# First expert stage and the linear-attention layer run as one stage

### What is the reference?

```python
# layer 0, feed-forward: 8 experts in 4 groups of 2, one group per token
w = (macro_full[:, :, None] * micro_full).reshape(T, NUM_EXPERTS)
gate = jax.nn.silu(jnp.einsum('td,edf->tef', xf, gate_w))
up = jnp.einsum('td,edf->tef', xf, up_w)
out = jnp.einsum('te,tef,efd->td', w, gate * up, down_w)
...
# layer 1, attention: 16 heads of 8
qkv = layernorm(x) @ w_qkv + b_qkv
q = jax.nn.elu(q) + 1.0
k = jax.nn.elu(k) + 1.0
kv = jnp.einsum('bhnd,bhne->bhde', k, v)
out = jnp.einsum('bhnd,bhde->bhne', q, kv)
z = 1.0 / (jnp.einsum('bhnd,bhd->bhn', q, k.sum(axis=2)) + 1e-08)
out = (out * z[..., None]) @ w_proj + b_proj
...
# layer 1, feed-forward: top 1 of 8 experts with a capacity of 512 tokens, silently dropping the rest
```

### What does the change do?

The two stages become one, with a list of steps per engine that is written out: `g0_t`, `g0_up`, `g0_d`, `g0_p` and `g0_f` are a slot's turn, up and gate product, down product, scatter and fetch; the number of a slot or batch is counted from its place in the list. Slots are no longer sorted by group but by the batch that fills them: `tables0` works out, from the running counts that layer 0 leaves after each batch, in which order the slots fill. A batch's `l1_get` waits until 2(b+1)+3 slots have been scattered (at most 19). Silu becomes x/2 (1 + tanh(x/2)), with the half in the gate weights; the copy of the turned slot and the first half of the combine go to ACT. ELU's minimum moves from POOL to ACT, and its maximum into the adding instruction of DVE. A slot's token numbers are read with one instruction: unfilled rows hold 65536, written with the zeros. The weights of layer 1's experts are loaded after the 19th down product. The regions of `xs` are zeroed in 54 pieces instead of 76.

```diff
-STEPS1 = [
...
+SLOTS = {0: 19, 3: 23}
...
+ORDER1 = sequences({
+    "PE": """
+        g0_t*2 g0_up*2 g0_d g0_t*2 g0_d g0_up*2 g0_d g0_t g0_up g0_t*2 g0_d g0_up g0_d g0_up g0_d g0_t g0_up g0_d*2 g0_t l1a_n g0_t g0_up g0_t
+        l1_kv l1_q g0_d g0_up l1_st l1a_n g0_t g0_up g0_d l1_q l1_o g0_up l1_tr l1_kv g0_d l1_pj g0_t l1_st l1a_n g0_d g0_up l1_q g0_t l1_o
+        l1f_n g0_d g0_up l1_kv l1t_r g0_t l1_tr l1a_n l1t_c g0_t l1_pj g0_d g0_up l1_st l1_q l1f_n g0_d l1_o l1_kv l1_tr l1t_r g0_t g0_up
+        g0_t*2 l1_pj l1t_c l1a_n l1_st g0_d l1_q g0_up l1f_n l1_o g0_d l1_kv l1_tr l1t_r g0_up l1_pj l1a_n l1t_c g0_d g0_up l1_q l1_st l1_kv
+        l1_o l1f_n g0_d l1t_r l1_tr l1_pj l1a_n l1t_c l1_st l1_q l1_o l1_kv l1_tr l1f_n l1t_r l1_st l1_pj l1t_c l1a_n l1_o l1_q l1_kv l1_tr
+        l1f_n l1t_r l1_pj l1t_c l1_st l1_o l1f_n l1t_r l1_tr l1_pj l1t_c l1f_n l1t_r l1t_c
+    """,
+    "DVE": """
+        g0_up*2 g0_d*2 g0_up*2 g0_d f2_on g0_up g0_d*2 g0_up*2 l1_add l1a_s g0_d g0_up g0_d*2 g0_up l1_add l1_kv l1a_s l1_qf l1_kf g0_up l1_st
+        g0_d g0_up g0_d l1_add l1_o l1a_s g0_up l1_kv l1_qf l1_kf l1_pj l1f_s g0_d*2 l1_st g0_up l1_o l1_add l1_qf l1a_s g0_d g0_up l1_kv
+        l1t_r l1t_m l1_kf l1t_w l1t_e l1t_c l1_pj l1f_s g0_d l1_add g0_up l1a_s l1_st l1t_i l1_o g0_d l1_kv l1t_r l1t_m l1_qf l1_kf l1t_w
+        g0_up l1_pj l1f_s l1t_e l1t_c l1t_i l1_st l1_add g0_d l1a_s g0_up l1_o g0_d l1_kv l1t_r l1t_m l1t_w l1_qf l1_kf g0_up l1_add l1_pj
+        l1a_s l1t_e l1t_c l1f_s g0_up l1_st g0_d l1t_i l1_kv l1_o l1t_r l1t_m l1t_w l1_qf l1_pj l1_kf g0_d l1f_s l1t_e l1t_c l1_st l1t_i l1_o
+        l1_kv l1_add l1a_s l1_qf l1_kf l1t_r l1t_m l1t_w l1_st l1_pj l1f_s l1t_e l1t_c l1t_i l1_o l1_kv l1t_r l1t_m l1_pj l1f_s l1_qf l1_kf
+        l1t_w l1t_e l1t_c l1_st l1t_i l1_o l1t_r l1t_m l1_pj l1f_s l1t_w l1t_e l1t_c l1t_i l1t_r l1t_m l1t_w l1t_e l1t_c l1t_i
+    """,
+    "ACT": """
+        g0_t*2 g0_up*2 g0_d g0_t*2 g0_d g0_up*2 g0_d g0_t*2 g0_up g0_d g0_t g0_d g0_up*2 g0_t g0_d g0_up g0_d l1a_y g0_d g0_t*2 l1a_n g0_up
+        l1_q l1_qe l1_ke g0_d g0_up l1a_y g0_t*2 l1a_n g0_up g0_d l1_q g0_up l1_qe l1_tr l1a_y l1_ke g0_t l1a_n g0_d*2 g0_up l1f_y l1_q l1f_n
...
+        l1f_n l1_tr l1t_w l1f_y l1f_n l1t_w
+    """,
+    "POOL": """
+        g0_p*5 l1a_s g0_p*3 l1a_s g0_p l1a_y*2 l1a_s g0_p*2 l1f_s g0_p l1a_s g0_p l1f_s l1a_s l1a_y g0_p*2 l1t_x l1f_s l1a_y*2 l1a_s g0_p*2
+        l1t_x l1f_s l1a_s l1a_y l1t_x g0_p*2 l1f_s l1t_x l1a_s l1f_s l1a_y*2 l1t_x l1f_s l1t_x l1f_s l1t_x*2
+    """,
+    "SP": """
+        g0_f*4 f2 g0_f*4 l1_get g0_f*4 l1_get*2 g0_f*4 l1_get*2 g0_f*3 l1_get*2 w1*7 l1_get w1*9
+    """,
+})
...
+            def g0_turn(s):
+                e.wait_ge(gx[s % 4], 16 * (s // 4 + 1))
+                e.wait_ge(sem["gT"], s)
+                for v in range(2):
+                    m = PE.transpose(ps[:, 6, 128 * v:128 * v + 128], xst0[s % 4][:, v, 0:128], ident)
+                m.then_inc(sem["turned"], 1)
+
+            def g0_up(s):
+                wt_ = wts0[s % 4]
+                e.wait_ge(sem["gT"], s + 1)
+                e.wait_ge(gw[s % 4], 16 * (s // 4 + 1))
+                for k in range(2):
+                    u, n, p = unit(("g0_up", s), k)
+                    e.wait_ge(drained[u], n)
+                    for jj in range(2):
+                        j = 2 * k + jj
+                        PE.matmul(p[:, 256 * jj:256 * jj + 256], wt_[:, 128 * j:128 * j + 128], xsT0[s % 2], start=True, stop=True)
+                        m = PE.matmul(p[:, 512 + 256 * jj:768 + 256 * jj], wt_[:, 512 + 128 * j:640 + 128 * j], xsT0[s % 2],
+                                      start=True, stop=True)
+                    m.then_inc(filled[u], 1)
+
+            def g0_down(s):
+                wt_, h = wts0[s % 4], hts0[s % 2]
+                for k in range(2):
+                    e.wait_ge(drained_of(("g0_up", s), k), after(("g0_up", s), k))
+                e.wait_ge(sem["g_y"], s)
+                for v in range(2):
+                    for j in range(4):
+                        at = 256 * v + 128 * (j // 2)
+                        m = PE.matmul(ps[:, 7, at:at + 128], h[:, j, 128 * v:128 * v + 128], wt_[:, 1024 + 128 * j:1152 + 128 * j],
+                                      start=(j % 2 == 0), stop=(j % 2 == 1), skip_group_check=True)
+                m.then_inc(sem["g_down"], 1)
...
+            def tables0():
...
+                flat = spare[0][:, 0:NB * 16]
+                cmp = flat.rearrange("p (n k) -> p n k", n=NB)
+                big = spare[0][:, 0:NS * NB].rearrange("p (s n) -> p s n", s=NS)
+                own.end(V.tensor_tensor(out=big, in0=bc(sl, 2, [128, NS, NB]), in1=bc(end, 1, [128, NS, NB]), op=ALU.is_ge))
+                own.end(V.tensor_tensor(out=big, in0=big, in1=bc(step, 1, [128, NS, NB]), op=ALU.mult))
+                own.end(V.tensor_reduce(out=at, in_=big, axis=AX.X, op=ALU.add))
+                three = flat[:, 0:3 * NS].rearrange("p (s n) -> p s n", s=NS)
...
+                V.tensor_scalar(out=row_at[:, 1, 0:NS], in0=es, scalar1=128.0, scalar2=None, op0=ALU.mult).then_inc(sem["tab"], 1)
...
-                            e.wait_ge(sem["g_act"], 2 * s + k + 1)
-                            V.tensor_tensor(out=hv, in0=p[:, 512:1024], in1=hv, op=ALU.mult).then_inc(drained[u], 1)
...
+            def g0_up(s):
+                for k in range(2):
+                    u, n, p = unit(("g0_up", s), k)
+                    hv = hts0[s % 2][:, 2 * k:2 * k + 2, :].rearrange("p j t -> p (j t)")
+                    e.wait_ge(sem["g_act"], 2 * s + k + 1)
+                    own.end(V.scalar_tensor_tensor(out=hv, in0=hv, scalar=1.0, in1=p[:, 0:512], op0=ALU.add, op1=ALU.mult))
                     settled()
+                    V.tensor_tensor(out=hv, in0=p[:, 512:1024], in1=hv, op=ALU.mult).then_inc(drained[u], 1)
+
+            def g0_down(s):
+                y, x_ = ysb0[s % 4], xst0[s % 4]
+                e.wait_ge(sem["g_half"], s + 1)
+                for v in range(2):
+                    m = V.scalar_tensor_tensor(out=y[:, v, :], in0=ps[:, 7, 256 * v + 128:256 * v + 256], scalar=x_[:, v, 130:131],
+                                               in1=y[:, v, :], op0=ALU.mult, op1=ALU.add)
+                m.then_inc(sem["g_y"], 1)
+                V.tensor_tensor(out=toku[:, s % 4, :], in0=x_[:, :, IDC], in1=w("trow")[:, 2 * (s % 4):2 * (s % 4) + 2],
+                                op=ALU.min).then_inc(sem["g_tok"], 1)
...
-                elif name == "l1_qe":
-                    e.wait_ge(drained_of(("l1_q", b)), after(("l1_q", b)))
-                    if b > 0:
-                        e.wait_ge(sem["q1_on"], b)
-                    settled()
-                    own.end(V.tensor_scalar(out=kf[:, :], in0=q1[i], scalar1=0.0, scalar2=None, op0=ALU.max))
                 elif name == "l1_qf":
-                    e.wait_ge(sem["elu_exp"], 2 * b + 1)
-                    settled()
-                    V.tensor_tensor(out=q1[i], in0=rr[0][:, :], in1=kf[:, :], op=ALU.add).then_inc(sem["q1_on"], 1)
+                    e.wait_ge(sem["q1_exp"], b + 1)
+                    V.scalar_tensor_tensor(out=q1[i], in0=q1[i], scalar=0.0, in1=rr[0][:, :], op0=ALU.max,
+                                           op1=ALU.add).then_inc(sem["q1_on"], 1)
...
-                elif name == "l1_ke":
-                    e.wait_ge(drained_of(("l1_kv", b)), after(("l1_kv", b)))
-                    if b > 0:
-                        e.wait_ge(sem["k1_on"], b)
-                    own.end(V.tensor_scalar(out=op_[0].rearrange("p g q -> p (g q)"), in0=kk, scalar1=0.0, scalar2=None, op0=ALU.max))
                 elif name == "l1_kf":
-                    e.wait_ge(sem["elu_exp"], 2 * b + 2)
-                    settled()
-                    V.tensor_tensor(out=kk, in0=rr[1][:, :], in1=op_[0].rearrange("p g q -> p (g q)"), op=ALU.add).then_inc(sem["k1_on"], 1)
+                    e.wait_ge(sem["k1_exp"], b + 1)
+                    V.scalar_tensor_tensor(out=kk, in0=kk, scalar=0.0, in1=rr[1][:, :], op0=ALU.max, op1=ALU.add).then_inc(sem["k1_on"], 1)
...
-                    for t in range(4):
-                        m = V.tensor_tensor(out=tc4[:, t, :].rearrange("p (h e) -> p h e", h=H), in0=pv[:, t, 0:128].rearrange("p (h e) -> p h e", h=H),
-                                            in1=bc(rd[:, t, :], 2, [128, H, 8]), op=ALU.mult)
-                    m.then_inc(drained[u], 1)
+                    V.tensor_tensor(out=tc4[:, :, :].rearrange("p t (h e) -> p t h e", h=H), in0=pv[:, :, 0:128].rearrange("p t (h e) -> p t h e", h=H),
+                                    in1=bc(rd, 3, [128, 4, H, 8]), op=ALU.mult).then_inc(drained[u], 1)
...
+                e.wait_ge(sem["turned"], s + 1)
+                A.copy(xsT0[s % 2], ps[:, 6, 0:256]).then_inc(sem["gT"], 1)
+
+            def g0_up(s):
+                if s > 1:
+                    e.wait_ge(sem["g_down"], s - 1)
+                for k in range(2):
```

(178 more changed lines are left out.)

243 lines of the change are left out of this document (100 added, 143 removed), and 4 rows, old and new, of the table SEMS.

### What did one profiled run look like?

How to read it: one execution, slowest core, us unless ns; L and a number is a source line. 1 busy time by engine, 2 the same in 40 slices (tenths; PEclk the granted TensorE clock), 3 DMA queues, 4 the chain that set the end, 5 groups by cost and what they waited for, 6 DMA issues and landing times.

```text
span 1432.3 us, 39482 instructions
## 1 busy us (share of the span) xinstructions
PE 1099.4 (77%) x16860; PEld 814.9 (57%) x16860; DVE 834.6 (58%) x2486; ACT 544.6 (38%) x919; POOL 484.7 (34%) x555
## 2 busy tenths in 40 slices
PE   5899938992766398376788888889888887762996
PEld 3677727992655266253455565656565564442885
DVE  6577744654877311525857768585858675733343
ACT  3223102221542132141456373737465553450442
POOL 3123331332767300424131324324231403022576
PEclk9999969996987599577899999999999999776998
DMA  9940033653200241211112021222121100103685
GB/s 375 397 180 18 19 112 105 198 160 114 89 15 23 62 95 47 66 51 52 50 45 61 12 69 52 56 58 63 51 62 48 46 22 11 53 20 102 150 212 112
DMA packets 89204, 126.46 MB, mean 88 GB/s; under 512 B 14914, under 2 KB 67396, under 8 KB 88612
## 3 DMA queue, kind: packets, MB, share of 16 engines
q1 hardware_dynamic: 72868, 107.79, 24.0%
q0 software_dynamic: 11936, 14.04, 4.4%
q10 hardware_dynamic: 4224, 2.10, 0.5%
HBM read 53.10 MB, written 44.83 MB: 68 GB/s over the span
## 4 chain that ended last, share of the span: by engine, by line
PE 26%; DVE 19%; ACT 8%; DMA 3%; POOL 3%; issue 3%; SPq 2%; POOLq 0%; DVEq 0%; ACTq 0%
DVE mx L1497 9%; ACT MW L1710 4%; PE ps L791 2%; PE ps L713 2%; PE ps L965 2%; PE ps L699 2%; PE ps L805 2%; DVE mx L1488 2%; PE ps L908 2%; PE ps L899 2%; PE ps L821 1%; PE ps L900 1%; DMA MW<-l_moe_dram 1%; DVE X L1028 1%; DVE bst L1000 1%
## 5 line engine op out<-in xcount | busy, mean ns | idle before, releaser
L1497 DVE TENSOR_REDUCE mx<-ps 128x2 f32<-128x1024 f32 (+3 forms) x176 | 188.5, 1120 | 33.2 <-PE ps L938 33.1
L1710 ACT ACTIVATE MW<-ps 128x1024 f32<-128x1024 f32 x160 | 154.6, 1028 | 74.9 <-PE ps L950 74.4
L1830 POOL DMA_INDIRECT xs<-xr,sidu x96 | 95.4, 994 | 141.9 <-DVE sidu L1158 104.2
L1773 POOL TENSOR_SCALAR rst<-bmv 128x4 f32<-128x4 f32 x64 | 15.6, 243 | 246.2 <-DVE bmv L1003 241.1
L713 PE MATMUL ps<-tmpA,MW 128*128 128x256 f32 x336 | 92.7, 392 | 6.9 <-DMA MW<-l_moe_dram 3.5
L965 PE MATMUL ps<-MW,Vp 128*16 128x128 f32 x2560 | 87.8, 279 | 3.6 <-ACT MW L1710 3.5
L531 PE MATMUL ps<-W,xr 128*128 128x128 f32 x192 | 38.3, 335 | 64.5 <-DVE xr L1013 35.3
L1858 POOL DMA_INDIRECT out_dram<-qf,toku x46 | 71.5, 1554 | 42.7 <-DVE toku L1320 34.5
L699 PE MATMUL ps<-MW 128*128 128x128 f32 x672 | 82.0, 275 | 3.0 <-DVE qf L1305 1.5
L699 PEld LDWEIGHTS ps<-MW 128*128 128x128 f32 x672 | 78.5, 192 | 3.4 <-issue 3.3
L938 PE MATMUL ps<-K,Q 64*128 64x512 bf16 (+3 forms) x512 | 62.8, 319 | 22.2 <-DVE mx L1497 15.3
(11 more groups left out here) (319 smaller groups left out, 2537.9 us busy)
## 6 DMA issues: line engine op xcount, KB each, us to landing
xs<-hb SPq DMA_DIRECT2D x66, 384.0 KB, 4.2
MW<-l_moe_dram SPq DMA_DIRECT2D x19, 768.0 KB, 5.5
MW<-l_moe_dram SPq DMA_DIRECT2D x23, 578.0 KB, 5.1
Q<-spl SPq DMA_DIRECT2D x48, 128.0 KB
K<-spl SPq DMA_DIRECT2D x48, 128.0 KB
Q<-spm SPq DMA_DIRECT2D x48, 128.0 KB
K<-spm SPq DMA_DIRECT2D x48, 128.0 KB
tmpA<-xs SPq DMA_DIRECT2D x42, 132.0 KB, 2.2
```

Of the source, the lines that this page charges most:

```text
L1497: V.tensor_reduce(out=mx[1][:, :, s0:s0 + ns, t], in_=p.rearrange("p (e n) -> p e n", e=2)[:, :, 0:ns * nk].rearrange("p e (s k) -> p e s ...
L1710: A.activation(P3[k % 2][:, 1024 * half:1024 * half + 1024], p, ACT.Exp).then_inc(drained[u], 1)
L1830: G.indirect_dma_start(out=xs[L], out_offset=bass.IndirectOffsetOnAxis(ap=sidu[:, 4 * b + t:4 * b + t + 1], axis=0), in_=src[:, t, 0:128 i ...
```

### How long did it take before?

| | before |
|---|---|
| time, median of 3 | 1473.27 us |
| span of the profiled execution | 1432.3 us |
| its own time | not recorded apart from the three timed runs |
| PE busy | 1099.4 us (77%) |
| DVE busy | 834.6 us (58%) |
| ACT busy | 544.6 us (38%) |
| POOL busy | 484.7 us (34%) |
| first expert slot is turned on PE | 216.2 us |
| last scatter of layer 1 issued | 490.8 us |

### What happened to the run time?

New time over old: 0.9834, so faster.

The changed kernel takes 1447.62 us, the median of 4 runs (1445.91 to 1450.0), against 1471.97 us (1469.35 to 1473.92, 4 runs) before. The ratio is 0.9834, with a 95% interval of 0.9807 to 0.986.

A forecast was written before the change was run, and what follows sets the result against it. DVE was taken to bound the merged stage: 166 us at 78% take 213, plus 12 for the last batch, 225 in all, ending 50 us earlier. Fixed orders and weight loads cut this to 45, giving 1428 us, range 1408 to 1454.

The forecast's parts named there:

- The expert stage runs at TensorE's pace, the attention stage at nobody's: Expert stage: TensorE busy 98.28 of 100 us; attention stage: in 130 us DVE busy 101.10, PE 85.28, none sets the pace.
- The dead time between the two goes: Between expert and attention stages: 18 us with 3.36 us of PE work; one stage can fill the other's gaps.
- DVE's work falls to about 166 us: Merged stage: about 166 us of DVE's 174 stay, with tanh passes added and copy, combine, ELU, index and division work removed.
- 178 us of PE, as the attention's matmuls run at a fuller clock: Merged stage: PE keeps 98 us for slots and some 80 us of attention, 178 in all.
- The 98 us taken for the slots: Expert slots: PE work of 98 us, kept unchanged because the merge moves no matmul.
- DVE at 78% takes 213 us, and the last batch 12 more: 225 us in all: Merged stage: 166 us of DVE work at its attention-stage rate, plus the last batch's chain after slot 19.
- The longer slot table hides under the scatters: Before the first slot: the longer table costs no time, hidden under scatters that land before the first fetch.
- It would be slower if tanh and exp needed different tables: ACT: some 40 table changes at 1283 ns each, plus stalls, would give near 1485 us; chance of slower 0.05.
- 45 us less in all: Whole kernel: 50 us less, a few lost to fixed orders and seven weight loads ahead of the last fetch.
- 50 were forecast: Merged stage: 225 us from the first slot at 216, ending at 441 where it was 491.

### Why was the prediction right in its direction and too large in size?

The forecast was 1428 us; it came to 1447.6, in the range of 1408 to 1454, with 24 of the 45 us. The main cause of the outcome: most of the gain comes from things that need no overlap. With all slots first and the attention behind them, no overlap at all, the kernel took 1454.9 us, 17 of the 24 us (ratio 0.9881 against 0.9834). The overlap itself, for which the forecast was made, is worth 7 us by the times and 9.3 us by the traces. So a kernel without any of it would have missed the range by only 1 us: that the time fell into the range says little for the mechanism.

- *The expert stage runs at TensorE's pace, the attention stage at nobody's.* Held. In a trace that spans 1470.7 us PE is busy 107.6 of 114.8 us in the slots and 93.4 of 156.4 us in the attention, DVE 111.2.
- *The dead time between the two goes.* Held, and it was undersold: it stood in the forecast as a gap to fill, not as a gain that any order would bring. From the last slot's scatter to the first batch added 13.1 us pass in the kernel before. Scatters land and POOL closes the stage until 339.8 us, 5.5 of them; the weights of layer 2's feed-forward, loaded only then, are there at 343.4, and DVE, idle for 10.65 us till then, converts them and clears buffers for 4 more. With the slots first and this border put back the kernel took 1467.6 us (on another chip, where the kernel before took 1473.2), without it 1454.9. The trace shows 5 of these 12 us in the stage itself, among other things because 3.1 us of POOL's work at the border come back at the end of the longer stage.
- *DVE's work falls to about 166 us.* Held: 163.5 us. The ELU step touched more than DVE: its two minima took 25.3 us of POOL (1.5 to 1.7 us each) and stood in each batch's chain. The instruction groups of the kernel before, POOL's minimum for q and for k in two of their forms:

```profile
L1878 POOL TENSOR_SCALAR rr<-qf 128x512 f32<-128x512 f32 x4 | 6.6, 1662 | 8.1 <-DVE Vp L1367 6.6 <-ACT qf L1635 1.4
...
L1882 POOL TENSOR_SCALAR rr<-tmpA 128x512 f32<-128x512 f32 x4 | 6.2, 1544 | 0.0
```

  With the slots first the attention stretch to the last scatter fell from 151.4 to 142.3 us. How much of that is the ELU's, and how much the division's, was not run apart.
- *178 us of PE, as the attention's matmuls run at a fuller clock.* Missed. PE is busy 195.3 us in the changed kernel and 201.0 before. The 98 us taken for the slots were read from a window of 100 us, and the slots last 115, with 107.6 us of PE. The forecast's time went by DVE, so this miss did not move it. The granted clock is 0.93 and 0.94 up to slot 19, and 0.70 in the 68 us behind it, where PE is busy 32 us.
- *DVE at 78% takes 213 us, and the last batch 12 more: 225 us in all.* This step failed. From the first slot to the last scatter it took 247.0 us (223.6 to 470.6), DVE at 66%. Busy time of that stretch in the kernel before and in the changed one:

```profile
219.50:498.80 279.30, 201.00 (x1110) 176.29 (x1110) 178.36 (x662) 79.71 (x160) 132.96 (x157) 0.83 0.30 92
223.60:470.60 247.00, 195.29 (x1110) 169.94 (x1110) 163.51 (x560) 104.40 (x232) 106.46 (x142) 0.89 0.32 102
```

  For 45.9 us at the start there are only slots (PE 41.5, DVE 24.0 us busy). For 141.2 us both run, and PE is the fuller engine with 121.9 us, 86%, before DVE with 102.0, 72%. Slot 19 is scattered at 410.7, and 59.9 us follow to the last scatter, in which five batches are finished and PE is busy 32 us: the last batch is added at 419.6 and scattered 51 us later. The last batch added, and the last scatter:

```profile
419.60 0.68 DVE L1429 TENSOR_TENSOR X<-hb,X 128x512 f32<-128x512 f32 x1
...
470.58 0.96 POOL L1958 DMA_INDIRECT xs<-xr,sidu  x1 [0.31 <-issue]
```

  The forecast put 12 us on this. The 78% were DVE's rate in the middle of the attention stage; over the whole of it, with its start and end, DVE reached 73% (111.2 of 151.4 us). That rate was carried to a stage in which, while the two overlap, PE is the fuller engine, and whose start and end have little to overlap with.
- *The longer slot table hides under the scatters.* Missed. The table takes DVE 7.0 us where it took 3.5, its last instruction starts at 210.5 us and not at 207.4, and the four weight loads that wait for it are issued at 211.9 and not at 208.3. The tokens, issued at 215.4, queue behind 3 MB of them and land for PE at 223.6; their packets begin at 221.2, when those of the weights, the last of which end at 222.6, are nearly through. With the tokens ahead of three of the weight loads the first slot was turned at 216.3 and the kernel took 1436.2 us, 11.4 us less by the medians and 9 by the ratios to the kernel before. The Trainium skill, DMA: Bandwidth & Descriptors, section "Queues, rings and completion order", has descriptors of one ring consumed in ring order on each DMA engine. The trace agrees: from issue to the first turn it took 8.2 us behind four weight loads and 2.9 us behind one.
- *It would be slower if tanh and exp needed different tables.* It did not come so. There is one table load of 1283 ns in the whole stage, ahead of the first exponential; the tanh instructions run from 229.0 to 395.7 us, before and behind it, and need none. The kernel before had two loads there, for silu and for the exponential. The Trainium skill, ScalarE: Activation LUTs, section "Table sets: the hidden batching unit", lists tanh in the set of exp. The trace agrees: behind the load for the exponential no tanh brings another.
- *45 us less in all.* It came to 24. From the first slot to the last scatter it takes 247.0 us and not 279.3, 32.3 less where 50 were forecast. The start lies 4.1 us later (223.6 and 219.5), and POOL's closing drain lasts 3.1 us longer (8.1 instead of 5.0 us from the last scatter to the next stage). That leaves 25.1 us at the start of the next stage.

An order halfway between the changed kernel's and the one with all slots first, with slot 19 at 390.8 us and not at 410.7, took 1463.3 us, more than either. None of its eight batches was scattered by then, against three in the changed kernel. So moving slot 19 ahead in the lists does not by itself shorten the end; whether another order would is open.

### What carries over to other kernels?

Before the overlap of two stages is priced, price the border: what engines wait for there (scatters that land, a load issued behind the barrier) goes away in large part without any interleaving, and cheaper operations in each item's chain pay without it too. What an engine does to close a stage may only move to the end of the merged one. Price the overlap in three parts, the head where only the first stage has work, the middle at the pace of the fuller engine, and the tail of one item's chain behind the last result that it needs; one rate for all of it, read from the middle of a stage, promises too much. Run the merged stage once without overlap: here it showed that 17 of the 24 us did not need the written-out order. Large loads that wait for a table should not stand in the queue ahead of the load that starts the stage.

### What did the hardware show that was not expected?

- The same kernel before gave a trace of 1432.3 and one of 1470.7 us. The second has four stretches in the windowed attention (at 741, 827, 913 and 998 us) in which PE's matmuls are issued in groups of 1 to 10 with 0.2 to 0.5 us between them; the changed kernel has four at 717, 803, 890 and 975 us. In both kernels each of them begins behind the tenth matmul of the same line. The traces of the other four kernels have four each as well, and only the first trace of the kernel before has none. Between that trace and the changed kernel's these stretches and what hangs on them make 27 us; why they come in one execution and not in another stays open.
- POOL's instruction that closes a stage (a drain) takes 2.65 us behind 32 indirect DMAs, 3.15 us behind 38, 5.27 us behind 64 and 5.76 us behind 70: with one stage in place of two it grows to nearly the sum. The last scatter's issue to the next stage's first load went from 5.0 to 8.1 us by that.
